# Small attention: the second copy of a normed row's last 64 channels, made by a product with the identity instead of a copy on GpSimd

### What does this kernel compute?

```python
def layer(h, p):
    wq, bq_, wk, bk_, wv, bv_, wo, bo_, g1, be1, w1, bf1, w2, bf2, g2, be2 = p
    r = h
    q = (h @ wq + bq_).reshape(b_, l_, H, HD)
    k = (h @ wk + bk_).reshape(b_, l_, H, HD)
    v = (h @ wv + bv_).reshape(b_, l_, H, HD)
    w = jax.nn.softmax(SCALE * jnp.einsum('blhd,bmhd->bhlm', q, k), axis=-1)
    o = jnp.einsum('bhlm,bmhd->blhd', w, v).reshape(b_, l_, d_)
    h = r + (o @ wo + bo_)
    h = _ln(h, g1, be1)
    ff = jax.nn.gelu(h @ w1 + bf1, approximate=False) @ w2 + bf2
    h = _ln(h + ff, g2, be2)
    return (h, None)
h, _ = jax.lax.scan(layer, h, (Wq, bq, Wk, bk, Wv, bv, ...))
```

### What was edited?

`x` and `x1` get 192 channels in place of 256, `twice`, its buffer of zeros and its two semaphores go, and VectorE's second step of the norm signals TensorE itself. For each row tile TensorE turns 128 channels as before, then turns 64 channels to partitions 0 to 63, and gets the same 64 channels on partitions 64 to 127 by an ordinary product of the row with the identity.

```diff
-        x, x1 = (sb(n, [ROWS, ROW_TILES, 2 * ROWS]) for n in ("x", "x1"))
+        x, x1 = (sb(n, [ROWS, ROW_TILES, DIM]) for n in ("x", "x1"))
...
                     pe.transpose(S.ps[:, bank, 0:ROWS], src[:, g, 0:ROWS], S.ident[:, :])
-                    pe.transpose(S.ps[:, bank, ROWS:2 * ROWS], src[:, g, ROWS:2 * ROWS], S.ident[:, :]).then_inc(ring.full_of(name), 1)
+                    pe.transpose(S.ps[0:REST, bank, ROWS:2 * ROWS], src[:, g, ROWS:DIM], S.ident[:, :])
+                    pe.matmul(S.ps[REST:ROWS, bank, ROWS:2 * ROWS], src[:, g, ROWS:DIM], S.ident[:, :], start=True,
+                              stop=True).then_inc(ring.full_of(name), 1)
...
-            def twice(src, normed, ready, layer, g):
-                pool.wait_ge(normed.sem, normed.at(layer, g + 1))
-                pool.tensor_tensor(src[:, g, DIM:], src[:, g, ROWS:DIM], zeros[:, :], ALU.add).then_inc(ready.sem, 1)
-
             def plus(layer, j, a, n):
+                pool.wait_ge(x1_ready.sem, x1_ready.at(layer, 3 * j + a + n))
...
-            for g in range(ROW_TILES):
-                twice(x, x_normed, x_ready, (0, 0), g)
...
-            twice(x, x_normed, x_ready, (0, layers), ROW_TILES - 1)
...
-                apply(layer, j, i, x1, ln1[:, 0, :], ln1[:, 1, :], x1_normed)
+                apply(layer, j, i, x1, ln1[:, 0, :], ln1[:, 1, :], x1_ready)
...
-                apply(layer, j, 3 + i, x, ln2[:, 0, :], ln2[:, 1, :], x_normed)
+                apply(layer, j, 3 + i, x, ln2[:, 0, :], ln2[:, 1, :], x_ready)
```

More of the change, by code:

```diff
@@ L740, in stage_small_attention @@
         small = sb("biases", [ROWS, layers, 14])
-        zeros = sb("zeros", [ROWS, REST])
         v_bias, h_bias = sb("v_bias", [ROWS, 2]), sb("h_bias", [ROWS, FCH])
@@ L750, in stage_small_attention @@
                     slot_places(2) + slot_places(0) + slot_places(1))
-        x_normed = count("x_normed", ROW_TILES)
         x_ready, x1_ready, plus_ready, bo_added = (count("x_ready", ROW_TILES), count("x1_ready", ROW_TILES),
                                                    count("plus_ready", 6), count("bo_added", 3))
-        x1_normed = count("x1_normed", ROW_TILES)
         var_out, rstd_out = count("variance_out", 18), count("rstd_out", 18)
@@ L1225, in plus, with slot @@
                                    ln1[:, 2, :].unsqueeze(1).to_broadcast([ROWS, n, DIM]), ALU.add).then_inc(plus_ready.sem, 1)
-            def slot(layer, b, ff=True, qkv=True, last_out=True):
+            def slot(layer, b, ff=True, qkv=True):
                 j, fl = (b + 2) % 3, ff_layer(layer, b)
-                if last_out:
-                    pl, pb = before(layer, b)
-                    twice(x, x_normed, x_ready, later(ff_layer(pl, pb), 1), 3 * ((b + 1) % 3) + 2)
                 if ff:
@@ L1234, in slot @@
                     root(fl, j, 1)
-                    twice(x1, x1_normed, x1_ready, fl, 3 * j)
-                    twice(x1, x1_normed, x1_ready, fl, 3 * j + 1)
                     plus(fl, j, 0, 2)
@@ L1241, in slot @@
                     root(fl, j, 2)
-                    twice(x1, x1_normed, x1_ready, fl, 3 * j + 2)
                     plus(fl, j, 2, 1)
@@ L1245, in slot @@
                     root(fl, j, 4)
-                    twice(x, x_normed, x_ready, later(fl, 1), 3 * j)
                     root(fl, j, 5)
-                    twice(x, x_normed, x_ready, later(fl, 1), 3 * j + 1)
             pool.memset(power[:, 0:1], 1e-5).then_inc(own.sem, own.up())
@@ L1252, in _ @@
             pool.memset(v[:, :, :, :], 0.0).then_inc(own.sem, own.up())
-            pool.memset(zeros[:, :], 0.0).then_inc(own.sem, own.up())
             pool.memset(nmax[:, :], 0.0).then_inc(own.sem, own.up())
@@ L1256, in _ @@
             pool.memset(v[:, :, :, 16:17], 1.0).then_inc(cleared, 1)
-            for g in range(ROW_TILES):
-                twice(x, x_normed, x_ready, (0, 0), g)
             add_o_bias((0, 0), "ahead", (0, -1), 0)
-            slot((0, 0), 0, ff=False, last_out=False)
-            slot((0, 0), 1, last_out=False)
+            slot((0, 0), 0, ff=False)
+            slot((0, 0), 1)
             pool.sem_clear(own.sem)
@@ L1393, in _ @@
             dve.wait_ge(stored, 48)
-            dve.nop().then_inc(x_normed.sem, ROW_TILES)
+            dve.nop().then_inc(x_ready.sem, ROW_TILES)
             dve.wait_ge(small_in, 32)
```

### What does the profiler show before the change?

How to read it: one execution, slowest core, us unless ns; L and a number is a source line. 1 busy time by engine, 2 the same in 40 slices (tenths; PEclk the granted TensorE clock), 3 DMA queues, 4 the chain that set the end, 5 groups by cost and what they waited for, 6 DMA issues and landing times. The chain is left out here.

```text
span 4063.7 us, 64126 instructions
## 1 busy us (share of the span) xinstructions
PE 3285.9 (81%) x25519; PEld 2234.3 (55%) x25519; DVE 1860.3 (46%) x4444; ACT 1156.3 (28%) x2392; POOL 843.4 (21%) x1101
## 2 busy tenths in 40 slices
PE   6499999999999998599986979995968573186599
PEld 6266666666656656356664736564735452165365
DVE  1454555555555555344442335452343358323444
ACT  1134343433434343243331133331114100011111
POOL 0022222222222222123322123232103104121000
PEclk7699999999999999699997989997979685588699
DMA  3200000000000000210032020022010111111000
GB/s 124 67 12 27 29 29 20 15 24 29 29 20 21 18 29 20 72 54 18 18 88 65 19 68 18 18 59 64 19 48 1 30 44 49 41 49 53 24 18 26
DMA packets 76422, 149.90 MB, mean 37 GB/s; under 512 B 8941, under 2 KB 54255, under 8 KB 74767
## 3 DMA queue, kind: packets, MB, share of 16 engines
q1 hardware_dynamic: 69635, 133.14, 10.3%
q0 software_dynamic: 6512, 12.83, 1.0%
HBM read 125.07 MB, written 28.43 MB: 38 GB/s over the span
## 5 line engine op out<-in xcount | busy, mean ns | idle before, releaser
L1212 POOL TENSOR_TENSOR sa_var_eps<-sa_meanvar,sa_power 128x1 f32<-128x1 f32 x216 | 47.3, 219 | 1037.4 <-DVE sa_meanvar L1320 1036.3
L1289 DVE TENSOR_REDUCE sa_nmax<-ps 108x12 f32<-108x1296 f32 (+1 forms) x132 | 193.3, 1464 | 126.5 <-PE ps L903 126.5
L1315 DVE TENSOR_TENSOR sa_sum<-ps,sa_x 128x192 f32<-128x192 f32 x216 | 75.5, 350 | 348.6 <-PE ps L985 223.5
L985 PE MATMUL ps<-sa_w,sa_hidden_T 128*128 128x192 f32 x1296 | 227.7, 329 | 0.0
L985 PEld LDWEIGHTS ps<-sa_w,sa_hidden_T 128*128 128x128 f32 x1296 | 208.5, 190 | 3.8 <-issue 2.5
L1097 ACT ACTIVATE sa_x_T<-ps 128x256 f32<-128x256 f32 x216 | 76.6, 383 | 397.6 <-PE ps L854 392.8
L859 PE MATMUL ps<-sa_x_T,sa_qkv_a 128*128 128x384 f32 x432 | 171.9, 522 | 18.8 <-ACT sa_x_T L1097 17.7
L1924 POOL TENSOR_TENSOR la_m_experts<-la_m_experts,la_max 108x1296 f32<-108x1296 f32 x44 | 103.6, 2354 | 350.4 <-DVE la_max L1977 350.4
L859 PE MATMUL ps<-sa_x_T,sa_w_a 128*128 128x384 f32 x432 | 170.2, 510 | 6.8 <-ACT sa_hidden_T L1135 6.3
L1113 ACT ACTIVATE sa_probs_T<-ps 108x1296 f32<-108x1296 f32 (+1 forms) x132 | 160.6, 1217 | 37.1 <-PE ps L919 36.7
L1974 DVE SCALAR_TENSOR_TENSOR la_m_experts<-ps,residual_images 108x1296 f32<-108x1296 f32 x44 | 66.1, 1501 | 196.4 <-PE ps L1658 196.3
(11 more groups left out here) (497 smaller groups left out, 7242.2 us busy)
## 6 DMA issues: line engine op xcount, KB each, us to landing
la_m_experts<-in_b_m SPq DMA_DIRECT2D x32, 576.0 KB
sa_w<-in_a_w SPq DMA_DIRECT2D x12, 576.0 KB, 3.7
sa_qkv_a<-in_a_qkv_a SPq DMA_DIRECT2D x12, 480.0 KB, 3.4
t_taps<-in_t_taps SPq DMA_DIRECT2D x1, 5103.0 KB
la_m_block_rows_in<-in_no_rows SPq DMA_DIRECT2D x2, 2462.5 KB, 11.6
f_experts<-in_f_w SPq DMA_DIRECT2D x8, 582.0 KB
sa_w_a<-in_a_w_a SPq DMA_DIRECT2D x12, 384.0 KB
la_w_qk<-in_b_qk SPq DMA_DIRECT2D x4, 1152.0 KB, 5.1
```

The source lines that it names most:

```text
L985: ins = pe.matmul(S.ps[:, ring.bank(name), 0:DIM], h1[:, c, i * ROWS:(i + 1) * ROWS], w2[:, c, :], start=c == 0, stop=c == FCH - 1)
L1289: dve.tensor_reduce(out, S.ps[0:w, 0:LANES, 0:CHUNKS * w].rearrange("p j (c k) -> p j c k", c=CHUNKS), AX.X, ALU.max, negate=True).then_in ...
```

### What were the times without the change?

| what | us |
|---|---|
| median of 3 runs | 4059.06 (4059.05 to 4059.82) |
| the profiled execution: its time, its span | 4065.63, 4063.7 |
| TensorE busy in 500 to 1000 us of the span | 465.83 of 500 |
| VectorE, ScalarE, GpSimd busy in the same stretch | 266.94, 200.97, 119.84 |
| granted TensorE clock in the same stretch | 1.00 |

### What happened to the run time?

Change in run time: +1.8%.

The kernel became slower: 4133.85 us (median of 4 runs, 4129.06 to 4136.31) against 4059.44 us beside it, 74 us between the medians. The ratio is 1.0175 with a 95% interval of 1.0157 to 1.0192, that is about 71 us, 64 to 78. In the profiled executions the last store of the stage was issued at 1764.1 us in place of 1694.9, 69.2 us later, while the whole span grew by 67.1 us (4063.7 to 4130.8): the loss lies in this stage. The profiled execution of the kernel before was itself 6 us above its median. The granted clock of TensorE is 1.00, the upper of its two levels, in 500 to 1000 us in both.

The account below looks back on a forecast made before the run. The prediction took TensorE to bound the stage. It added 0.2 us in each of 36 slots, 7 us, less 1 to 2 us for the removed copies, and forecast 4065 us, range 4059 to 4075.

Parts of the forecast that it names:

- What was removed: Copies on GpSimd: TensorE hardly waited for them, so removing them gives back about 1 to 2 us at the stage's ends.
- The price of a row in line: Product added to each of 216 turned rows: 0.11 us more overlapped, 0.22 in line; 23 to 48 us in all.
- What the waits hide: x and x1 rows: much added time falls into TensorE's waits, leaving 0.2 us a slot, 7 us over 36 slots.
- the strongest case given: Third x row and x1 rows: turn and product don't overlap, 0.44 us a slot, 16 us, kernel at 4075 us.

### Why was the prediction wrong?

**The main cause.** The kernel became 71 to 74 us slower because each of 216 row tiles got a float32 product of 64 columns behind its turns (its transpositions by the identity). TensorE waits on the trip to such a product and back, about 0.29 us between two turns, on top of the 0.22 us of the product's two records: a row took 0.73 us, where its four records in line would take 0.44. Widening the same product to all 128 columns, with the number of records unchanged, took the kernel from 4133.85 to 4082.94 us: 51 us go with the 64 columns, and the 23 us that are left over the kernel before (4059.92) with the records. The product at partitions 0 to 63 in place of 64 to 127 took 4136.52 us, so the place doesn't matter. With half as many trips and the same products the kernel took 4111.19 us. A turn of 64 columns doesn't wait: with a turn on the full width and a turn of 64 columns over its first half in place of the product, the kernel took 4065.42 us. That TensorE changes the shape of its tile there (its rows by its columns) is inferred from these runs, and from similar waits at other changes of shape in the trace before, shown below.

The Trainium skill, "TensorEngine Tiling (Array Packing)", section "Key Properties", says that a change of tiling mode, not merely of the tile, drains TensorE. The traces fit that: for 0.17 to 0.20 us ahead of the product no weights are loaded, where a full-width turn's are loaded while the turn before it runs. The section "Restrictions" of the same page says that column tiling can't be used with the transpose mode for float32 operands. That fits a turn of 64 columns, which followed a full one after 0.11 us without any wait. What goes on in the array during the wait no run here shows.

**What was removed: right, as far as it can be measured.** The prediction said that the copies on GpSimd were off the path and gave back 1 to 2 us. Without them, and with nothing in their place, the kernel took 0.9998 of the time before (0.9989 to 1.0008). So at most some 5 us came back, and whether it was the 1 to 2 us this can't tell.

**The price of a row in line: wrong, and this is the step that failed.** The prediction took 0.11 us a record from a run of products of one shape, and asked only whether turn and product overlap: "overlapped, a row costs 0.11 us more, in line 0.22". It put the change of shape at nothing, without a reason. In line a row went from 0.22 to 0.73 us, 0.51 more; 0.22 of that are the two records, which don't overlap with the turn, and 0.29 the trip to the product of 64 columns and back. That twenty-four products of one shape, spread over four groups of output partitions, overlap was read rightly, but says nothing of a turn followed by a product of another shape. The profile held the warning. These two groups stand in the trace before (the timeline of TensorE):

```profile
800.41 0.59 PE L869 MATMUL ps<-sa_wo_a,sa_heads_T 128*128 128x192 f32 x2
800.93 0.59 PE L872 MATMUL ps<-sa_wo_b,sa_heads_T 64*128 64x192 f32 x2
```

Two records of 192 columns take 0.33 us where only their own kind follows (36 took 6.03 us). Here the next group has a tile of 64 rows, and the one behind it, at 801.45 us, a tile of 32 columns, and the same two records take 0.52 each time: 0.19 us more at these two changes of shape.

**What the waits hide: right in kind, too large in size.** Each of the 36 slots of the stage turns three x rows (for queries, keys and values) and three x1 rows (for the hidden layer). The prediction let most of the extra time behind the first two x rows and at the x1 rows go into waits and left 0.2 us a slot, at worst 0.44. Six rows at 0.51 us are 3.1 us a slot, and 1.92 of it came through, 69 us over 36 slots. About 0.6 us fell into waits: in the trace before, the product of queries and keys started 0.51 us after the turn ahead of it (827.09 to 827.60) where 0.20 is usual, and the third x1 row 0.38 us after the second's last turn (806.57 to 806.95) where 0.11 is. Of the rest a part was never added: the product of queries and keys is another shape than a turn, too, and that change, 0.20 in place of 0.11 us (807.09 to 807.29), was there twice in a slot before. Where a row cost only its records in line, as with the product on all columns, 0.63 us a slot came through (0.36 from the turned maxima over the x rows to the projection, 3.26 in place of 2.90, and 0.27 over the x1 rows, 1.75 in place of 1.48), not 0.44. So even without the change of shape the strongest case given, 4075 us, would have been 8 us short of the 4082.94 measured.

### What carries over to other kernels?

Before a TensorE instruction is added, compare its tile, rows by columns, with those of its neighbours: a product on fewer columns than its neighbours can cost its records and the trip to another shape and back, here 0.29 us, more than the 0.22 of its records. Keep the shape (a full-width turn that is partly overwritten by the next took 0.11 us), or put all instructions of one shape together (half as many trips took some 23 us off). And relieving an engine for which nobody waits, as GpSimd here, saved no time that could be measured.

### What did the runs show of the hardware?

A float32 turn of 64 columns follows a full turn after 0.11 us, without a wait. A float32 product of 64 columns at the same partitions doesn't: it follows after 0.20 us, and 0.15 us more pass until the next instruction behind its records. Within full width, going from turn to product and back cost nothing: 0.12 and 0.11 us between neighbours. Products of 64 columns in a row wait only once: two, four and six records took 0.37, 0.58 and 0.80 us until the next instruction, each time 0.15 more than in line.
